# DIEN forward pass: the third second-layer attention matmul of a body, issued in the next body's first step

## The edit

In step 7 layer 2 is no longer issued (`u < UN - 1`). In step 0 of the next body, if attention of the body before is still to be done, layer 2 of pair 2 is issued behind the state matmuls and ahead of layer 1 of pair 3, with the count of the pair before (`m - 1`). It waits for the same relu. The other engines' programs are the same.

```diff
@@ -762,6 +762,8 @@
                         width = phase.att_before if u == 0 else phase.att
                         if u == 2 and phase is ALONE_FIRST:
                             pe.wait_ge(s_hqs, 1)
+                        if u == 0 and width:
+                            att_layer2(2, width, m - 1)
                         if width:
                             att_layer1(p, width, m)
                         if u == UN - 2:
@@ -774,7 +776,7 @@
                         pe.wait_ge(r_ok, t1)
                         seed(bank_r, into, R_, x_of)
                         seed(bank_n[1 - q], into, N_, x_of)
-                        if width:
+                        if width and u < UN - 1:
                             if u == 3 and phase.att_before:
                                 pe.wait_ge(s_sc, body + 1)
                             att_layer2(p, width, m)
```

## The computation

```python
def _gru_outputs(keys, lengths, wih, whh, bih, bhh):
    ...
    def step(h, inp):
        g, v = inp
        gh = h @ whh.T + bhh
        i_r, i_z, i_n = jnp.split(g, 3, axis=-1)
        h_r, h_z, h_n = jnp.split(gh, 3, axis=-1)
        r = jax.nn.sigmoid(i_r + h_r)
        z = jax.nn.sigmoid(i_z + h_z)
        n = jnp.tanh(i_n + r * h_n)
        h_new = (1.0 - z) * n + z * h
        h = jnp.where(v, h_new, h)
        return (h, jnp.where(v, h, 0.0))

def _attention_scores(query, keys, lengths, w1, b1, w2, b2, w3, b3):
    q = jnp.broadcast_to(query[:, None, :], keys.shape)
    ai = jnp.concatenate([q, keys, q - keys, q * keys], axis=-1)
    h = jax.nn.relu(ai @ w1 + b1)
    h = jax.nn.relu(h @ w2 + b2)
    s = (h @ w3 + b3)[..., 0]
    ...
    return jax.nn.softmax(s, axis=-1)
```

## The kernel as it stood

| what | value |
|---|---|
| time, median of 3 (range) | 1094.29 us (1092.13 to 1095.02) |
| the profiled execution: time, span | 1104.36 us, 1102.6 us |
| TensorE busy, of the span | 978.2 us (89%) |
| VectorE, ScalarE, GpSimd busy | 68%, 49%, 50% |
| mean granted TensorE clock | 0.955 of full speed |
| chain of waits, by engine | PE 66%, DVE 14%, issue 7%, ACT 5%, POOL 3%, DMA 2% |
| bodies whose first step carries attention (relu of layer 2, line 917) | 40: 27 of 128 columns, 13 of 256 |
| layer 2 matmul records (line 664) | 320: two for each of four pairs in 40 bodies |

### One profiled run, no edit

How to read it: one execution, slowest core, us unless ns; L and a number is a source line. 1 busy time by engine, 2 the same in 40 slices (tenths; PEclk the granted TensorE clock), 3 DMA queues, 4 the chain that set the end, 5 groups by cost and what they waited for, 6 DMA issues and landing times.

```text
span 1102.6 us, 24331 instructions
## 1 busy us (share of the span) xinstructions
PE 978.2 (89%) x6041; PEld 828.4 (75%) x6041; DVE 753.2 (68%) x2915; ACT 536.2 (49%) x1687; POOL 548.7 (50%) x684
## 2 busy tenths in 40 slices
PE   4699999999999999989999998999788878777876
PEld 2698888888888889878788777887687756565654
DVE  7556666666666666677788876887656566666665
ACT  7345555555555554554555544555434334434432
POOL 5776766767667676656777665774620000000000
PEclk9569999999999998999999998999988799999998
DMA  4111111111111111111111111221250111010010
GB/s 126 18 23 25 30 26 26 26 26 31 27 26 26 28 29 24 27 25 32 32 31 32 25 35 30 38 36 32 28 35 21 27 28 29 19 38 19 19 38 0
DMA packets 103327, 32.84 MB, mean 30 GB/s; under 512 B 92980, under 2 KB 102645, under 8 KB 103285
## 3 DMA queue, kind: packets, MB, share of 16 engines
q1 hardware_dynamic: 86004, 23.49, 10.2%
q0 software_dynamic: 17280, 8.88, 6.9%
HBM read 21.10 MB, written 0.73 MB: 20 GB/s over the span
## 4 chain that ended last, share of the span: by engine, by line
PE 66%; DVE 14%; issue 7%; ACT 5%; POOL 3%; DMA 2%; DVEq 1%; POOLq 0%; SPq 0%; ACTq 0%
PE bank_r L644 22%; PE bank_n L644 7%; PE bank_r L638 7%; PE bank_z L644 6%; PE bank L664 6%; PE bank L657 4%; PE bank_n L638 4%; DVE m_t L1162 4%; ACT r_t L942 4%; PE bank_z L638 4%; PE bank L658 4%; DVE az_t L1175 3%; DVE keep_t L1179 3%; POOL fetched L491 3%; DVE bank_n L1168 2%
## 5 line engine op out<-in xcount | busy, mean ns | idle before, releaser
L491 POOL DMA_INDIRECT fetched<-emb,stage_idx x520 | 495.3, 952 | 154.4 <-issue 140.2
L942 ACT ACTIVATE r_t<-bank_r,bias_col 128x64 f32<-128x64 f32 (+1 forms) x432 | 144.7, 339 | 366.9 <-PE bank_r L644 366.7
L1162 DVE SCALAR_TENSOR_TENSOR m_t<-bank_n,bias_col,r_t 128x64 f32<-128x64 f32 (+1 forms) x432 | 134.3, 314 | 240.9 <-ACT r_t L942 200.7
L644 PE MATMUL bank_r<-keep_t,minus_r 128*128 128x64 f32 (+1 forms) x864 | 186.0, 302 | 86.9 <-DVE keep_t L1179 64.4
L644 PEld LDWEIGHTS bank_r<-keep_t,minus_r 128*128 128x128 f32 x864 | 135.5, 198 | 163.5 <-DVE keep_t L1179 132.5
L644 PE MATMUL bank_n<-state,gw 128*128 128x64 f32 (+1 forms) x864 | 188.1, 304 | 0.0
L947 ACT ACTIVATE z_t<-bank_z,bias_col 128x64 f32<-128x64 f32 (+1 forms) x432 | 144.8, 339 | 75.9 <-PE bank_z L644 65.5
L644 PE MATMUL bank_r<-v_t,gw 128*128 128x64 f32 (+1 forms) x864 | 178.1, 292 | 1.4
L644 PE MATMUL bank_z<-state,gw 128*128 128x64 f32 (+1 forms) x864 | 170.3, 283 | 0.0
L1168 DVE SCALAR_TENSOR_TENSOR bank_n<-m_t,bias_col,bank_n 128x64 f32<-128x64 f32 (+1 forms) x432 | 136.7, 320 | 14.9
L644 PEld LDWEIGHTS bank_r<-v_t,gw 128*128 128x128 f32 x864 | 135.1, 199 | 12.8 <-DVE v_t L1189 7.9
(11 more groups left out here) (156 smaller groups left out, 1085.5 us busy)
## 6 DMA issues: line engine op xcount, KB each, us to landing
ring<-state SPq DMA_DIRECT2D x160, 64.0 KB
mult<-att_dram SPq DMA_DIRECT2D x72, 128.0 KB, 3.1
fetched<-emb,stage_idx POOLq DMA_INDIRECT x520, 2.4
gw<-gate_w SPq DMA_DIRECT2D x1, 768.0 KB, 5.2
aw<-att_w SPq DMA_DIRECT2D x2, 256.0 KB, 3.6
att_dram<-ring SPq DMA_DIRECT2D x4, 128.0 KB
ring<-ints SPq DMA_DIRECT2D x1, 411.0 KB, 3.8
gw<-gate_w SPq DMA_DIRECT2D x2, 192.0 KB, 5.4
```

Of the source, the lines that this page charges most:

```text
L491: return nc.gpsimd.indirect_dma_start(out=dst, out_offset=None, in_=emb[:, :], in_offset=bass.IndirectOffsetOnAxis(ap=idx, axis=0))
L644: last = mm(to[:, lo:lo + width], w_of(mode), h[:, at:at + width], start=False, stop=True, skip_group_check=True)
L942: last = A(r_t[:, at:at + width], bank_r[:, lo + at:lo + at + width], ACT.Sigmoid, bias=bias(mode, R_))
L1162: last = v.scalar_tensor_tensor(m_t[:, at:at + width], bank_n[q][:, hn + at:hn + at + width], bias(mode, HN_), r_t[:, at:at + width], ALU. ...
```

## A guess before measuring

The prediction took TensorE's instruction stream to bound the kernel where the change acts; 11 us from 27 narrow bodies plus 4 us from 13 wide ones gave 15 us, 1094.3 to 1079 us, range 1067 to 1090 us.

## On the chip

New time over old: 0.9853, so faster.

The changed kernel took 1077.69 us (median of 5, 1077.22 to 1086.50) against 1093.93 us before (median of 5, 1089.91 to 1095.02). The ratio is 0.9853, with a 95% interval from 0.9805 to 0.9902: 16.2 us faster. The profiled execution of the changed kernel is the one of 1086.50 us; it has the same work in a shorter span than the profiled execution before (1102.6 us), at nearly the same mean granted TensorE clock (0.954 after, 0.955 before).

What follows compares the result with a forecast made beforehand.

Steps and rivals of the forecast that it cites:

- The gap before the next body's first matmul is work held by layer 2's wait: TensorE, body's end: the gap, 0.65 us narrow and 0.70 us wide, is register and branch work starting after the relu wait.
- a gap of constant length behind the last matmul: TensorE, body's end: gap follows the last matmul, saving about 0.3 us in narrow bodies alone, 1086 us; no separate chance given.
- 0.4 us for a narrow body (0.5 us earlier, 0.1 us paid for layer 2): Narrow bodies: state matmul 0.5 us earlier, 0.1 us charged for layer 2 in the first step; 27 bodies, 11 us.
- 0.3 us for a wide body, held down by GpSimd's gathers: Wide bodies: gap shrinks by about 0.5 us, partly lost to waits for gathered inputs; 13 bodies, 4 us.
- The estimate of 21.1 us for sixteen gathers: GpSimd: four gathers with their index copy take 5.28 us; the sixteen a body wants take 21.1 us.
- layer 2's 0.43 us that only change places: Wide bodies, TensorE: no slack in the first step, so layer 2's 0.43 us move there from the body's end.
- 15 us in all: Whole kernel: 11 us from narrow and 4 us from wide bodies, 1094.3 to 1079 us; faster had chance 0.83.
- The rival of a slower kernel, about 1105 us: Register work begins after the last seeds; layer 2 lengthens first steps by 0.22 us narrow, 0.43 us wide; slower: 0.07.

## Afterwards

### Why the prediction was right in its sum, and where its terms were off

**The main cause.** TensorE's stream can't begin a body's register and branch work before it has passed its last wait in the old body. Layer 2 in step 7 made that a wait for a relu on ScalarE, which in a narrow body ended 0.66 us after the sigmoid `r_t` that the seeds wait for. The change took this wait away, and the next body's first matmul came 0.66 us earlier: a narrow body fell from 17.10 to 16.44 us. With the change kept and the wait put back into step 7 in front of a matmul of 8 constant columns, narrow bodies took 17.08 us and the kernel 1.0034 times the time before (0.9991 to 1.0078). With a matmul of layer 2's size left in step 7 but fed with constants, so that it waits for nothing, they took 16.45 us and the kernel 0.9806 (0.9719 to 0.9893). Where the matmul stands is worth nothing; the wait is worth all of the gain. That the held work is register and branch work is shown on VectorE, where the chain of waits names pieces of it; on TensorE the profile has only a gap, and what fills it is read from the program.

**The gap before the next body's first matmul is work held by layer 2's wait**: this step was right, by those two runs. The alternative that the prediction named, a gap of constant length behind the last matmul, is excluded: behind the same matmul it was 0.65 us with the wait and 0.15 us without.

The Trainium skill ("Advanced Engine Details and Errata", section Sequencer Loop) has the sequencer push an engine instruction into a queue, where it waits for its semaphores, and run control instructions itself. Had layer 2's wait been of that kind, the register work would have gone ahead while layer 2 waited, and taking the wait away would have gained nothing. In this kernel the work didn't go ahead: narrow bodies took 17.08 us with the wait and 16.45 us without it. The trace agrees with the other half: once the wait is passed, the register work runs while the engine is busy, in the changed kernel while TensorE still works through the seeds (378.61 to 379.32 us, with the state matmul 1.20 us after the end of `r_t` at 378.55 us).

**0.4 us for a narrow body (0.5 us earlier, 0.1 us paid for layer 2)** was too small: it is 0.66 us. The prediction counted from the start of layer 2's matmul (391.28 us) to a point at 390.75 us for the seeds' wait that no row shows; the first seed stands at 390.65 us in the chain of waits, which gives 0.63 us, and counted from the ends of the relu and of the sigmoid the step is 0.66 us. And layer 2 costs the narrow first step nothing: from its first state matmul to the matmul of `v_t` in the next step pass 2.28 us before (392.36 to 394.64 us) and after (379.75 to 382.03 us), because ScalarE and VectorE set that time. Bodies 0 to 24 gave 16.1 us in the two profiles, with some us of chance in single bodies, where the prediction had 11 us for all narrow bodies.

**0.3 us for a wide body, held down by GpSimd's gathers** came near in size (0.23 us in MIX bodies, 21.29 to 21.06 us) for a wrong reason, and that step failed. With half of the gathers a MIX body still took 20.95 us against 21.06 us, while GpSimd stood idle for almost half of it; and with all sixteen gathers a MIX body took 20.69 us once VectorE was freed. The estimate of 21.1 us for sixteen gathers was four times one group of 5.28 us, in which the index copy took 0.40 us where most take 0.19 or 0.20 us; sixteen gathers without a wait for a buffer took 20.37 us. What held the wide bodies is VectorE: its register work at the body's end starts behind its own last wait, the one for the last state, and the first step's `m_t` came 1.33 us after that wait, 0.65 us after its input `r_t` was ready. Without that wait MIX bodies fell from 21.06 to 20.69 us. The step's other term, layer 2's 0.43 us that only change places, was off too: the next body's first matmul came 0.85 us earlier, with layer 2 out of the tail, and the first step then grew by 0.60 us, from 2.48 to 3.08 us, but not through layer 2. With a matmul of its size left in step 7 without the wait, and so none in the first step, that step still took 3.03 us, and with the wait put back and layer 2 in the first step a MIX body was only 0.15 us longer than before (21.44 against 21.29 us). VectorE took back most of what TensorE had gained.

**15 us in all** against 16.2 us measured: a narrow term too small and a wide term too large (4 us against about 1.3 us in the profiles, since softmax bodies gave back what MIX bodies saved) nearly cancelled. That the sum came so close is luck. How a single softmax body gains or loses up to 1.5 us between kernels was not followed up.

**The rival of a slower kernel, about 1105 us**, wanted register work that begins only behind the last seeds. It begins at the seeds' wait and runs under them, as the gap of 0.15 us behind the last matmul without the wait shows.

### What to carry to other kernels

At the end of a register-counted loop body, look on each engine for the last wait before the branch, not for the last instruction: in this kernel the loop's register work started there, on TensorE and on VectorE, and work with a late input belongs behind the loop's first instructions of the next round. An operation with its wait can move at no cost into a step that other engines bound, as layer 2 did in the narrow bodies (2.28 us before and after). When one engine's loop end is shortened, read the same place on the others; here VectorE's came up next, and shortening its last product did nothing, while taking that product's wait away made a wide body 0.37 us shorter.

### What the runs showed of the hardware

The time from an engine's last wait to its first operation of the next body hardly depended, in these kernels, on what the engine itself ran meanwhile. On VectorE in wide bodies it was 1.33 us in four kernels: with a 0.44 us product behind the wait (in the changed kernel and in the one with the matmul but no wait), with a 0.19 us product, and with the wait one product earlier. On TensorE in narrow bodies it was 1.19 us behind the relu with one matmul left to run and 1.20 us behind `r_t` with two seeds left to run; in wide bodies it was 1.49 us behind the relu and 1.45 us behind `r_t`. This delay is invisible in the busy shares; the chain of waits shows it as "issue" on TensorE and as short DVEq pieces on VectorE.
